# Graph layer and mixture of experts: the expert stage's first tables, weights and rows prepared inside the last block, two blocks' stages laid between the first pairs

## What was changed

- The expert weights, the bias rows and the row buffers move to the place of `u` (the blocks' own products), whose front parts are used up block by block. So the weights are loaded during block 13, the bias rows during block 14 and the first six pairs' rows during block 15.
- The early table is built during block 15 from blocks 0 to 12 and covers 36 tiles (18 pairs) instead of 48. Pairs 0 and 1 are normalised, turned and split in block 15; pair 0's hidden layer is computed there too.
- Block 14's gate, count and routing and all of block 15's stage come in pieces after pairs 0 to 9 on TensorE (`after`), and in matching places on ScalarE, VectorE and GpSimd. The late table is built at pairs 10 to 12.
- Bodies 14 and 15 and the first 18 pairs are written out instead of looped; rounds have six pairs on every engine (TensorE had four).
- The output tiles `o2` and `ids` get six buffers instead of two. The hidden layer's PSUM banks rotate through three instead of two pairs of two; the turned tile has one bank.
- Table values for the loads on the sync engine are read several at a time.

```diff
-EARLY = (N - 2 * BN - E * (P - 1)) // P // 24 * 24
+EARLY = (N - 3 * BN - E * (P - 1)) // P // (2 * RING) * (2 * RING)
+ASSURED = EARLY // 2 // RING
...
-        H2B, YB, T2B = 0, 4, 6
+        H2B, YB, T2B = (2, 3, 0), (5, 7), 6
+        LASTG, LASTB = PB, AGG + 1
...
-        wd2 = sb("wd2", [P, KH, E * D], F32, two)
-        rows2 = sb("rows2", [P, RING, 2, ROW], F32, two)
...
-        o2 = sb("o2", [P, 2, 2, D], F32, two)
+        o2 = sb("o2", [P, RING, 2, D], F32, two)
...
+        wd2 = u[:, WD0:BD0].rearrange("p (k n) -> p k n", k=KH)
+        bdb = u[:, BD0:ROWS0]
+        rows2 = u[:, ROWS0:TAIL0].rearrange("p (k t w) -> p k t w", k=RING, t=2)
...
# sync engine
+            def load_weights(c):
+                if c % 4 == 2:
+                    k = c // 4
+                    sp.wait_ge(x2_done, BD0 // BN)
+                    sp.dma_start(wd2[:, k, :], wd[:, k * E * D:(k + 1) * E * D]).then_inc(wd_in, 16)
...
+            def load_first_rows(c):
...
+                if c == 13:
+                    sp.wait_ge(x2_done, NB - 1)
+                    sp.wait_ge(early_done, 1)
+                    sp.wait_ge(scattered, 16 * BT * (NB - 3))
+                    load_rows(sp, [(k, k) for k in range(2)])
+                if c == 15:
+                    load_rows(sp, [(k, k) for k in range(2, RING)])
...
+            block_loads(NB - 3, 0, load_weights)
+            block_loads(NB - 2, 1, load_bias)
+            block_loads(NB - 1, 0, load_first_rows)
...
+            later_rows(1)
+            later_rows(2, pads=True)
             sp.wait_ge(tab_done, 1)
             sp.wait_ge(scattered, 16 * BT * NB)
             sp.wait_ge(padded, 16 * (E + 1))
-            with sp.Fori(EARLY // 2 // RING, PAIRS // RING) as i:
-                later_rows(i)
+            with sp.Fori(ASSURED, ROUNDS) as r:
+                later_rows(r)
...
# scalar engine
+            for p in range(2 * RING):
+                ln_hi2(p + 2, p % 2)
+                hidden_hi(p + 1, (p + 1) % RING)
+                after(p)       # p 1: gate copy of 14; 2: norm of 15; 4: its split; 5, 7: its gelus; 8: its gate copy
...
# vector engine
             for c in range(NC):
-                behind(NB - 1, 1, c, 16 * (starts + NB // 2))
-                route(NB - 2, 0, c)
-                if c == 5:
+                behind(NB - 2, 0, c, 16 * (starts + NB // 2))
+                route(NB - 3, 1, c)
+                if c == 0:
+                    early_table(0)
+                if c == 1:
+                    early_table(1)
+                if c == 3:
                     early_table(2)
-                if c == 11:
+                if c == 10:
+                    early_table(3)
+                if c == 14:
                     normalise2(0, 0, 32)
-                if c == 14:
                     normalise2(1, 1, 32)
+                if c == 15:
                     ln_lo2(0, 0)
-            ln_lo2(1, 1)
+                    ln_lo2(1, 1)
+                split_lo(NB - 1, c)
...
+            def chain_first(p):
+                if p == 2:
+                    for c in range(7, 11):
+                        route(NB - 2, 0, c, LASTG)
+                if p == 3:
+                    route(NB - 2, 0, 13, LASTG)
+                    route(NB - 2, 0, 14, LASTG)
+                if p == 4:
+                    ln_lo(NB - 1, 1, LASTB)
+                if p == 9:
+                    for c in range(7, 11):
+                        route(NB - 1, 1, c, LASTG)
+                if p == 10:
+                    route(NB - 1, 1, 13, LASTG)
+                    route(NB - 1, 1, 14, LASTG)
...
+            def chain_last(p):
+                if p == 1:
+                    residual(NB - 1, 1, LASTB)
+                    dve.wait_ge(x2_done, NB)
+                    ln_stats(ln_index(NB - 1), x2_tile(1))
+                if p == 2:
+                    ln_scalars(ln_index(NB - 1))
+                    row_scalars(NB - 1, 1)
+                if p == 4:
+                    route(NB - 2, 0, 12)
+                if p == 10:
+                    late_table(0)
+                    late_table(1)
+                if p == 11:
+                    route(NB - 1, 1, 12)
+                    late_table(2)
+                if p == 12:
+                    late_table(3)
+                    late_table(4)
...
# gpsimd
-            rstd(ln_index(NB - 1))
-            exps(NB - 2)
-            scatter(NB - 2, 0)
-            exps(NB - 1)
-            scatter(NB - 1, 1)
...
+            for p in range(2 * RING):
+                store(p // RING + 1, p % RING)
+                if p == 0:
+                    rstd(ln_index(NB - 1))
+                if p == 1:
+                    exps(NB - 2)
+                if p == 3:
+                    scatter(NB - 2, 0)
+                if p == 6:
+                    exps(NB - 1)
+                if p == 8:
+                    scatter(NB - 1, 1)
...
# tensor engine
             for c in range(NC):
-                behind(NB - 1, 1, c)
-                gate_and_count(NB - 2, c)
-                if c == 11:
+                behind(NB - 2, 0, c)
+                gate_and_count(NB - 3, c)
+                if c == 14:
                     turn2(0, 0)
-            turn2(1, 1)
-            hidden2(0, 0)
-            pe.wait_ge(run_done, NB - 1)
-            for c in range(2 + KH):
-                gate_and_count(NB - 1, c)
...
+                    turn2(1, 1)
+                if c == 15:
+                    pe.wait_ge(gelu_done, (NB - 2) * KH + 3)
+                    hidden2(0, 0)
+                chunk(NB - 1, 1, c)
+            hidden2(1, 1)
+            turn2(2, 0)
...
+            def after(p):
+                if p == 0:
+                    turn_sums(NB - 1, LASTB)
+                    gate(NB - 2, LASTG)
+                if p == 1:
+                    turn_gate(NB - 2, LASTG)
+                if p == 2:
+                    count(NB - 2, LASTG)
+                if p == 3:
+                    turn_norm(ln_index(NB - 1), 0, LASTB)
+                if p == 4:
+                    pe.wait_ge(run_done, NB - 1)
+                if p in (4, 6):
+                    for h in range(p - 4, p - 2):
+                        hidden(NB - 1, h, (LASTB, LASTG)[h % 2])
+                if p == 7:
+                    gate(NB - 1, LASTG)
+                if p == 8:
+                    turn_gate(NB - 1, LASTG)
+                if p == 9:
+                    count(NB - 1, LASTG)
...
+            for r in range(ASSURED):
+                round2(r * RING, p=r * RING)     # expert, hidden2, turn2, after for each of six pairs
```

More of the change, by code:

```diff
@@ L50 @@
 MAXT = N // P + E
-assert MAXT % 24 == 0
 PAIRS = MAXT // 2
 EPS = 1e-5
-PASS = 4
 RING = 6
+assert PAIRS % RING == 0
 WG = 32
-EARLY = (N - 2 * BN - E * (P - 1)) // P // 24 * 24
+EARLY = (N - 3 * BN - E * (P - 1)) // P // (2 * RING) * (2 * RING)
+ASSURED = EARLY // 2 // RING
+ROUNDS = PAIRS // RING
+assert ASSURED == 3
 C_ID, C_TRI, C_ONE = 0, P, 2 * P
@@ L163, in bass_gnn_moe_kernel @@
         two = ctx
-        wd2 = sb("wd2", [P, KH, E * D], F32, two)
-        rows2 = sb("rows2", [P, RING, 2, ROW], F32, two)
[L166 to L169, removed]
         xh2 = sb("xh2", [P, 2, 2 * P], F32R, two)
         xl2 = sb("xl2", [P, 2, 2 * P], F32R, two)
+        half2 = sb("half2", [P, 2, 2, D], F32, two)
+        ids = sb("ids", [P, RING, 2], U32, two)
+        fill = sb("fill", [P, G * BN - 8 * P - 4 * D - 2 * RING], F32, two)
         hid2 = sb("hid2", [P, 2, KH, 2 * P], F32, two)
-        ids = sb("ids", [P, 2, 2], U32, two)
-        half2 = sb("half2", [P, 2, 2, D], F32, two)
-        o2 = sb("o2", [P, 2, 2, D], F32, two)
+        o2 = sb("o2", [P, RING, 2, D], F32, two)
+        assert 4 * KH * P == G * BN and RING * 2 * D <= G * BN
+        WD0, BD0 = 0, KH * E * D
+        ROWS0 = BD0 + E * D
+        TAIL0 = ROWS0 + RING * 2 * ROW
+        assert TAIL0 + 4 * D <= (NB - 1) * BN
+        wd2 = u[:, WD0:BD0].rearrange("p (k n) -> p k n", k=KH)
+        bdb = u[:, BD0:ROWS0]
+        rows2 = u[:, ROWS0:TAIL0].rearrange("p (k t w) -> p k t w", k=RING, t=2)
+        tail0 = u[:, TAIL0:TAIL0 + 4 * D].rearrange("p (s n) -> p s n", s=2)
         raw_in = [sem(f"raw_in{s}") for s in range(RAW)]
@@ L202, in bass_gnn_moe_kernel, with h2_bank, t2_bank, load_rows @@
         o_done = [sem(f"o_done{s}") for s in range(RING)]
-        stored = [sem("stored0"), sem("stored1")]
+        stored = [sem(f"stored{s}") for s in range(RING)]
         def ln_index(q):
             return q + NC
[L209 to L218, removed]
+        def h2_bank(k, h):
+            return H2B[(2 * k + h // 2) % 3]
+        def t2_bank(i):
+            return H2B[2] if isinstance(i, int) and i == 1 else T2B
+        def load_rows(eng, pairs):
+            _, at = nc.values_load_multi_w_load_instructions(
+                tab[0:1, 0, bass.ds(pairs[0][1] * 2, 2 * len(pairs))], engines=[mybir.EngineType.SP], min_val=0, max_val=DUMMY,
```

(286 more changed lines are left out.)

57 lines of the change are left out of this document (22 added, 35 removed).

## The program it belongs to

```python
def layer(x, adj):                       # x 8192 x 128, adj 8192 x 8192, all float32
    n = layernorm(x)
    cat = concat([n, adj @ n], axis=-1)
    x = x + relu(cat @ gnn_weight + gnn_bias)          # weight 256 x 128
    n = layernorm(x)
    H = gelu(n @ W1 + b1)                              # 128 -> 512
    probs = softmax(H @ Wg + bg)                       # 8 experts
    e = argmax(probs)
    return x + probs[e] * (H @ Wd[e] + bd[e])          # one expert a row, 512 -> 128
```

## Baseline

| What | Value |
|---|---|
| Time, median of 3 (lowest to highest) | 1010.0 us (1009.6 to 1010.27) |
| The profiled execution's own time | 1008.72 us |
| Its span in the profile | 1006.7 us |
| Mean granted TensorE clock | 0.992 |
| TensorE busy | 962.5 us, 96% of the span |
| VectorE busy | 805.2 us, 80% |
| ScalarE busy | 729.8 us, 72% |
| GpSimd busy | 394.9 us, 39% |
| TensorE's share of the chain that ended last | 83% |
| DMA | 294.75 MB, mean 293 GB/s |

### Profiler output for the unedited kernel

The page is one execution under the profiler, slowest core; times in us unless marked ns, Lnnn a source line. Parts: engine busy times, 40 slices in busy tenths (PEclk is TensorE's granted clock), DMA queues, the critical chain, the costliest instruction groups (busy, mean ns, idle before and its releaser), DMA issues.

```text
span 1006.7 us, 17006 instructions
## 1 busy us (share of the span) xinstructions
PE 962.5 (96%) x4984; PEld 790.8 (79%) x4985; DVE 805.2 (80%) x1358; ACT 729.8 (72%) x967; POOL 394.9 (39%) x446
## 2 busy tenths in 40 slices
PE   5999999999999999999999999999999997999994
PEld 3777787878787878787878787878787875799994
DVE  4778888888888888888888888888888887565662
ACT  6877787777777777777777777777787775445552
POOL 5773203333333242424141515151515153765554
PEclk9999999999999999999999999999999999899998
DMA  8666998989898989898989898989898985232220
GB/s 326 226 235 217 339 355 327 367 331 361 340 364 336 364 332 366 330 370 329 368 332 362 336 358 337 363 336 363 334 369 332 356 342 201 60 97 78 76 73 22
DMA packets 58958, 294.75 MB, mean 293 GB/s; under 512 B 8729, under 2 KB 19484, under 8 KB 26032
## 3 DMA queue, kind: packets, MB, share of 16 engines
q1 hardware_dynamic: 54432, 285.80, 76.3%
q0 software_dynamic: 4352, 8.53, 2.3%
q10 hardware_dynamic: 144, 0.07, 0.0%
HBM read 285.24 MB, written 9.65 MB: 293 GB/s over the span
## 4 chain that ended last, share of the span: by engine, by line
PE 83%; POOL 7%; DVE 3%; issue 2%; SPq 1%; ACT 1%; DMA 1%; POOLq 0%; DVEq 0%; ACTq 0%
PE ps L888 25%; PE ps L890 24%; PE ps L889 24%; PE ps L1020 4%; PE ps L961 1%; POOL ms L814 1%; POOL rs L826 1%; DVE st L463 1%; POOL md L815 1%; PE ps L906 1%; PE ps L915 1%; PE ps L967 1%; PE ps L941 1%; POOL out L871 1%; DVE lo L456 1%
## 5 line engine op out<-in xcount | busy, mean ns | idle before, releaser
L456 DVE TENSOR_TENSOR lo<-raw,hi 128x1024 fp32r<-128x1024 f32 x512 | 613.1, 1223 | 66.0 <-ACT hi L317 43.8
L317 ACT CAST hi<-raw 128x1024 fp32r<-128x1024 f32 x512 | 532.6, 1053 | 149.0 <-PE ps L890 140.7
L888 PE MATMUL ps<-hi,zh 128*128 128x512 f32 x1024 | 408.2, 399 | 9.2 <-DVE lo L456 8.7
L890 PE MATMUL ps<-hi,zl 128*128 128x512 f32 x1024 | 399.8, 390 | 0.0
L889 PE MATMUL ps<-lo,zh 128*128 128x512 f32 x1024 | 399.2, 390 | 0.0
L888 PEld LDWEIGHTS ps<-hi,zh 128*128 128x128 f32 x1024 | 192.2, 188 | 71.6 <-DVE lo L456 19.9
L890 PEld LDWEIGHTS ps<-hi,zl 128*128 128x128 f32 x1024 | 192.2, 188 | 41.5
L889 PEld LDWEIGHTS ps<-lo,zh 128*128 128x128 f32 x1024 | 192.5, 188 | 37.1
L814 POOL TENSOR_TENSOR ms<-st 128x4 f32<-128x4 f32 x32 | 32.6, 1020 | 332.2 <-DVE st L463 328.8
L839 POOL DMA_INDIRECT buckets<-rows,slot x64 | 65.5, 1023 | 167.1 <-DVE slot L605 151.2
L830 POOL TENSOR_TENSOR ex<-cst,df 128x32 f32<-128x32 f32 x16 | 99.6, 6227 | 46.9 <-DVE df L572 46.9
(11 more groups left out here) (105 smaller groups left out, 757.6 us busy)
## 6 DMA issues: line engine op xcount, KB each, us to landing
raw<-in_adj SPq DMA_DIRECT2D x256, 1024.0 KB, 5.7
xg<-in_x SPq DMA_DIRECT2D x32, 256.0 KB, 4.8
rows<-buckets SPq DMA_DIRECT2D x72, 66.0 KB
wd<-in_wd SPq DMA_DIRECT2D x1, 2048.0 KB, 8.5
out<-o,ids POOLq DMA_INDIRECT x72
buckets<-rows,slot POOLq DMA_INDIRECT x64, 5.4
buckets<-padrows SPq DMA_DIRECT2D x9, 66.0 KB
bdb<-in_bd SPq DMA_DIRECT2D x1, 512.0 KB, 3.3
```

The costliest lines, as they stand in the source:

```text
L317: act.copy(hi[:, j % HL, :], raw[:, c % RAW, h, :]).then_inc(hi_done, 1)
L456: nc.vector.tensor_tensor(lo[:, j % HL, :], raw[:, c % RAW, h, :], hi[:, j % HL, :].bitcast(F32), ALU.subtract).then_inc(lo_done, 1)
L888: nc.tensor.matmul(dst, ah, bh, start=start, stop=False)
L890: return nc.tensor.matmul(dst, al, bh, start=False, stop=stop)
```

## Measured

The kernel now needs 1.1% less time.

The changed kernel takes 998.93 us (998.29 to 1000.09) against 1009.99 us: a ratio of 0.9892, with a 95% interval from 0.9875 to 0.9909. It is 11.1 us faster, about 1.1%. The profiled execution took 998.62 us, its span is 996.8 us.

The account below looks back on a forecast made before the run. TensorE was taken to bound the kernel up to the end of block 15's products and again in the later pairs. Savings of 12.6 us less 8 us taken back gave 4.6 us less: 1005 us, range 997.5 to 1011.5 us.

Parts of the forecast that it names:

- what the change takes back: From block 15 through the pairs: VectorE stall 2 us, waits on in-order engines some 4 us, pair 18's rows 2 us; 8 us.
- The hole: TensorE from block 15's last products to 910 us: idle time and lower clock that can go, 12.6 us in all.
- 7.8 us idle: TensorE from 847.2 to 868.5 us, block 15's serial stage: busy 13.49 of 21.30 us, so 7.8 us can go.
- 2.2 us of clock: TensorE from 847.2 to 868.5 us: mean granted clock of 0.84, about 2.2 us (0.16 of 13.5) can go.
- 2.6 us of stalls behind the first pair: TensorE from 868.5 to 910 us: busy 38.89 of 41.50 us, so 2.6 us can go.
- The giveback inside block 15: VectorE in the last block, busy 43.08 of 50 us, gets first tables, two normalisations and two splits: 2 us of stall.
- The stall of the pairs by the stages' chains: In the pairs, VectorE waits for results of GpSimd's powers, scatters and row statistics before going on: some 4 us.
- Pair 18: Its rows wait for block 15's scatters, which are queued behind stores until about pair 14: 2 us.
- The landing time of 5.4 us: Block 15's scatters, queued behind stores until about pair 14, were taken to need 5.4 us to land.

## Afterwards

### Why the prediction was wrong

The forecast was faster by about 5 us, to 1005 us; it became 11.1 us, to 998.93 us. The direction and the source of the gain were right. The kernel before had a hole of TensorE between block 15 and the first pair, 21.3 us with 13.49 us of work at a mean granted clock of 0.84. Filling it is the main cause of the measured gain: the first expert product now starts 1.5 us behind the last product of block 15. What failed is the forecast of what the change takes back: it was put at 8 us, and on TensorE it measured 3.4 us.

- The hole. Idle time and lower clock between the last product of block 15 and 910 us were put at 12.6 us (7.8 us idle, 2.2 us of clock, 2.6 us of stalls behind the first pair). The sum at the end of this list bears it out. With the stages laid back into one stretch ahead of the pairs, and all else as changed, the hole was 21.0 us again and the kernel took 1011.91 us, 13.0 us more than the changed kernel.
- The giveback inside block 15 was put at 2 us, since VectorE had only 6.9 us spare there and got the first tables and the preparation of two pairs (normalising and splitting). TensorE waited 1.6 us for VectorE's split of the adjacency, so the size was right. The reason was right in part at most: both waits are over by 821.15 us, VectorE starts that preparation at 839.10 us, and with it moved behind the block (1000.85 us) TensorE still waited 1.5 us. Ahead of the longer wait VectorE sat 2.1 us for GpSimd's row statistics, as it did in the kernel before, where TensorE did not wait; what is new ahead of it is the first tables, but no run took them out alone.
- The stall of the pairs by the stages' chains was put at 4 us. This is the main step that failed: the wait that it named does not occur. The reasoning was that GpSimd's two powers of 5.5 us and its scatters have no room beside a pair's stores, so VectorE waits for their results. GpSimd did fall behind, by up to 11.3 us, but VectorE waited for none of its results in the stage of the pairs, because its program takes them up late enough: the second power ended at 899.34 us and was used at 903.25 us (the first at 874.44 and 874.80 us, which is close). TensorE was idle for 1.8 us over all the pairs. What the backlog holds up is GpSimd's stores. The changed kernel has six output buffers in place of two, which stood in the diff and were left out of the sum. With two buffers in the changed kernel VectorE waited 20.4 us for stores, still for no result of GpSimd, and the time was 1011.93 us. So the buffers are worth 13.0 us here and only 1.4 us in the kernel before (1008.55 us), where GpSimd had no such work between stores. The gain needs both: the stages between the pairs, and the deeper buffers.
- Pair 18 is the first whose rows need block 15's last scatter, and its wait for them was put at 2 us. No such wait occurs. The landing time of 5.4 us came from a row dominated by scatters under the adjacency's stream; between 900 and 930 us scatters landed in 2.7 us at the median.
- The sum by measured terms: 12.6 us less 1.6 and 1.8 us is 9.2 us; the changed kernel's first block product started 0.8 us later (18.8 against 18.0 us), which leaves 8.4 us, and the last two pairs' products start 8.4 us sooner. The 2.2 us for the clock in it is an estimate, so that it closes to a tenth is partly luck. A further 1.4 us, behind the last store, was in no term and stays unexplained; the rest up to 11.1 us is the difference between profiled executions and medians.

The Trainium skill says in "Perfetto Trace Analysis", section Optimization Strategy, that a gap which keeps repeating on the engine that should be saturated can mean too few buffers for the next tile. The run with two buffers agrees in the cause, though there the repeated gap is VectorE's, with eight waits for stores, 20.4 us; on TensorE, the engine to keep busy, two waits for VectorE's combine come out of it, 9.5 us.

### What to carry to other kernels

When a serial stage is cut into pieces behind a stream of other work, look first at which in-order engine gets long pieces, and ask how many tiles of the stream it may fall behind before somebody waits. Here six output buffers held a backlog of about three pairs at no cost, and with two the whole gain was lost. Count a backlog as a stall only where a buffer count or a dependence turns it into a wait, and look in the program for how late each result is taken up. And take landing times from the stretch in which the transfer will run, not from the median of the whole kernel.

### What was not expected of the hardware

Loading 2 MB of weights and 0.5 MB of bias rows between the adjacency's pieces cost TensorE nothing. The trace has all five of these loads between 692 and 747.2 us; from 680 to 747.2 us TensorE was busy for 67.16 of 67.20 us, as in the kernel before, with a DMA share of 0.98 against 0.93. The span behind the last store's start was 7.1 to 7.2 us in the three kernels with the stages between the pairs (after, two buffers, pairs prepared behind the block) and 8.5 to 8.6 us in the three with one stretch (before, six buffers there, stages in one stretch); no run tells why.
